# Local attention in another order of steps, with the band mask added by 64x64 tiles

**Profiler page.** The page is one execution under the profiler, slowest core; times in us unless marked ns, Lnnn a source line. Parts: engine busy times, 40 slices in busy tenths (PEclk is TensorE's granted clock), DMA queues, the critical chain, the costliest instruction groups (busy, mean ns, idle before and its releaser), DMA issues. The chain is left out here.

```text
span 1462.3 us, 42159 instructions
## 1 busy us (share of the span) xinstructions
PE 1364.2 (93%) x16630; PEld 962.0 (66%) x16630; DVE 1059.5 (72%) x2489; ACT 944.1 (65%) x2499; POOL 687.0 (47%) x841
## 2 busy tenths in 40 slices
PE   4999999879999998897999999979989999989999
PEld 3677777547776776564677777755556666657776
DVE  4788888578888887574888888857646667656665
ACT  2455555479888887334888888843456776755533
POOL 4454544289888886114788888822112111100000
PEclk9999999999999999899999999989989999999999
DMA  8200000000000000000000000002200000000000
GB/s 230 70 3 4 4 3 3 3 1 4 6 5 5 5 5 5 4 1 1 1 5 5 5 5 5 5 7 60 59 2 2 3 3 3 2 3 8 16 15 22
DMA packets 36436, 21.88 MB, mean 15 GB/s; under 512 B 13149, under 2 KB 35218, under 8 KB 35986
## 3 DMA queue, kind: packets, MB, share of 16 engines
q1 hardware_dynamic: 36242, 19.19, 5.1%
HBM read 12.91 MB, written 2.10 MB: 10 GB/s over the span
## 5 line engine op out<-in xcount | busy, mean ns | idle before, releaser
L1179 ACT ACTIVATE w_prob_l<-w_score_bank_l,w_bias_l,w_inv_norm_l 128x128 f32<-128x128 f32 x512 | 226.1, 471 | 5.6 <-DVE w_bias_l L1041 5.5
L1108 POOL TENSOR_TENSOR w_half_turn_l<-w_raw_l,w_rot_s_l 128x256 f32<-128x256 f32 x256 | 203.9, 826 | 45.1 <-ACT w_raw_l L1151 45.1
L1125 POOL TENSOR_TENSOR w_inv_norm_l<-w_clipped_l,minus_half 128x16 f32<-128x16 f32 x64 | 204.3, 3192 | 5.7 <-ACT w_prob_l L1179 0.6
L1037 DVE TENSOR_REDUCE w_negmax_l<-w_score_bank_l 128x8 f32<-128x1024 f32 x64 | 78.4, 1225 | 81.8 <-PE w_score_bank_l L1274 81.8
L1231 PE MATMUL w_qk_bank_l<-w_qkv,w_hT_l 128*128 128x512 f32 x256 | 124.3, 609 | 10.5 <-DVE w_rot_l L1016 6.9
L322 DVE TENSOR_REDUCE n_negmax<-n_q_low 128x8 f32<-128x1024 f32 x64 | 78.3, 1224 | 47.5 <-PE n_q_low L756 47.3
L1179 ACT ACTIVATION_READ_ACCUMULATOR w_prob_l<-w_score_bank_l,w_bias_l,w_inv_norm_l 128x1 f32 x512 | 112.5, 220 | 0.0
L341 DVE RECIPROCAL n_inv_sum<-n_y_bank 128x128 f32<-128x128 f32 x64 | 61.3, 958 | 69.4 <-PE n_y_bank L838 68.2
L595 ACT ACTIVATE n_prob<-n_q_low 128x512 f32<-128x512 f32 x128 | 72.7, 595 | 50.4 <-PE n_q_bank L816 50.4
L1702 DVE SCALAR_TENSOR_TENSOR x_all<-x_y,x_weight,x_all 128x128 f32<-128x128 f32 x256 | 72.1, 344 | 44.7 <-PE x_y L1812 44.4
L439 POOL TENSOR_SCALAR n_var_eps<-n_mv 128x8 f32<-128x8 f32 (+1 forms) x16 | 3.2, 200 | 206.5 <-DVE n_mv L306 176.7
(11 more groups left out here) (230 smaller groups left out, 4082.2 us busy)
## 6 DMA issues: line engine op xcount, KB each, us to landing
mask<-in_mask SPq DMA_DIRECT2D x4, 512.0 KB, 7.0
out<-x_all SPq DMA_DIRECT2D x8, 256.0 KB, 2.3
before<-z_all SPq DMA_DIRECT2D x16, 127.0 KB
x_all<-in_x SPq DMA_DIRECT2D x3, 512.0 KB, 7.1
ctx_all<-in_ctx SPq DMA_DIRECT2D x3, 512.0 KB, 7.0
w_qkv<-in_L_ffn_wqkv SPq DMA_DIRECT2D x2, 768.0 KB
e_w<-in_L_ffn_w SPq DMA_DIRECT2D x2, 512.0 KB
mask<-neg_mask SPq DMA_DIRECT2D x2, 512.0 KB, 5.4
```

What stands on the lines that cost most here:

```text
L1037: dve.tensor_reduce(negmax[u][:, :], score_bank[:, :].rearrange("p (h k) -> p h k", h=WH), AX.X, ALU.max, negate=True).then_inc(s["max_rea ...
L1108: last = pool.tensor_tensor(half(half_turn, t), half(raw, 1 - t), table, ALU.mult)
L1125: pool.tensor_tensor(inv_norm[u][:, :], clipped[u][:, :], g["minus_half"][:, 0:2 * WH], ALU.pow).then_inc(s["inv_norm_ready"], 1)
L1179: last = act.activation(prob[u][:, slot, :], score_bank[:, slot * P:(slot + 1) * P], ACT.Exp, scale=inv_norm[u][:, head:head + 1], bias=bi ...
```

**Old kernel.**

| | before |
|---|---|
| median of 3 runs | 1457.91 us (1453.72 to 1458.64) |
| profiled execution | 1464.13 us, span 1462.3 us |
| TensorE matmuls busy | 1364.2 us (93%) |
| VectorE busy | 1059.5 us (72%) |
| ScalarE busy | 944.1 us (65%) |
| GpSimd busy | 687.0 us (47%) |
| granted TensorE clock, mean | 0.98 |

**Reference program.**

```python
h = shift_token(x); q, k, v = jnp.split(h @ wqkv, 3, axis=-1)   # 8 heads of 64
q, k = l2norm(q) * qs, l2norm(k) * ksc
q = q * cos * scale + rotate_half(q) * sin * scale
k = k * cos / scale + rotate_half(k) * sin / scale
sim = einsum(8 * q, k); sim = where((i < j) | (i > j + 64), -max, sim)
x = x + (softmax(sim) @ v) @ wo
```

**Change tried.** VectorE takes the cosines from `qk_bank` first, at the head of its slot, and ScalarE's square and then its copy follow; TensorE's next projection waits for the copy in place of the cosines. The half turns of q, and those of k, are one instruction each. The band mask is added by four matmuls of 64x64 (two to a bank, on different quarters of the array) in place of two of 128x128; for the second bank the table's halves are rolled. All engines' slots are reordered.

```diff
-                wait(dve, "square_ready", q)      # cosines
+                wait(dve, "qk_ready", q)
 # VectorE, slot
-                    divide_second(i - 4)
+                    cosines(i - 1)
                     add_sines_of_k(i - 2)
                     row_max(i - 3)
                     take_probT(i - 4)
                     normalise_k(i - 2)
-                    cosines(i - 1)
+                    squared_norms(i - 1)
                     invert_first_sums(i - 3)
                     add_to_z(i - 5)
-                    squared_norms(i - 1)
+                    divide_second(i - 3)
 # GpSimd
                 for a in range(2):
-                    for t in range(2):
...
-                        last = pool.tensor_tensor(half(half_turn, t), half(raw, 1 - t), table, ALU.mult)
+                    halves = lambda buf: buf[u][:, a * IN:(a + 1) * IN].rearrange("p (h t r) -> p h t r", h=WH, t=2)
+                    table = rot_s[:, a, :].rearrange("p (t r) -> p t r", t=2).unsqueeze(1).broadcast_to(
+                        [P, WH, 2, WD // 2])
+                    last = pool.tensor_tensor(halves(half_turn), halves(raw)[:, :, ::-1, :], table, ALU.mult)
 # GpSimd, slot
+                    inverse_norms(i - 2)
                     half_turns(i - 1)
                     divide_first(i - 3)
-                    inverse_norms(i - 1)
 # ScalarE
-                wait(act, "qk_ready", q)          # take_raw
+                wait(act, "cos_done", q)          # take_square
 # ScalarE, slot
-                    take_raw(i - 1)
+                    shift_tokens(i)
                     take_attT(i - 5)
                     take_square(i - 1)
-                    shift_tokens(i)
+                    take_raw(i - 1)
                     take_v(i - 2)
                     exponentials(i - 3, 0)
                     exponentials(i - 3, 1)
                     take_qkT(i - 2)
 # TensorE
-                wait(pe, "cos_done", q - 1)       # project_qk
+                wait(pe, "raw_ready", q - 1)
                 for bank in range(2):
-                    pe.matmul(score_bank[:, 512 * bank:512 * bank + 512], identb,
-                              band.unsqueeze(1).broadcast_to([P, 4, P]), start=True, stop=False,
-                              skip_group_check=True)
+                    for i in range(2):
+                        src, dst = slice(64 * i, 64 * i + 64), slice(64 * ((i + bank) % 2), 64 * ((i + bank) % 2) + 64)
+                        pe.matmul(score_bank[dst, 512 * bank:512 * bank + 512], identb[src, src],
+                                  band[src, bank, :].unsqueeze(1).broadcast_to([64, 4, P]), start=True, stop=False,
+                                  skip_group_check=True)
 # TensorE, slot
                     project_v(i - 2)
                     project_attended(i - 5)
+                    project_qk(i)
+                    transpose_qk(i - 2)
                     times_values(i - 4)
-                    transpose_qk(i - 2)
-                    project_qk(i)
 # constants
-    cb[:, CB["band"]] = band
+    cb[:, CB["band"]] = np.concatenate([band, np.roll(band, -64, 0)], 1)
```

More of the change, by code:

```diff
@@ L61 @@
 _at = 0
-for _name, _n in (("ident", P), ("pick", 4 * P), ("three", P), ("band", P), ("bias", 4 * 3 * P)):
+for _name, _n in (("ident", P), ("pick", 4 * P), ("three", P), ("band", 2 * P), ("bias", 4 * 3 * P)):
     CB[_name] = slice(_at, _at + _n)
@@ L929, in wide_stage @@
         ident, identb = cf[:, CF["ident"]], cb[:, CB["ident"]]
-        band = cb[:, CB["band"]]
+        band = cb[:, CB["band"]].rearrange("p (b k) -> p b k", b=2)
         IN = WH * WD
@@ L1075, in slot @@
                     set_up()
-                if within(i - 4, NSEQ):
-                    divide_second(i - 4)
+                if within(i - 1, NSEQ):
+                    cosines(i - 1)
                 if within(i - 2, NSEQ):
@@ L1091, in slot @@
                     add_to_z(i - 5)
-                if within(i - 1, NSEQ):
-                    squared_norms(i - 1)
+                if within(i - 3, NSEQ):
+                    divide_second(i - 3)
             return slot
@@ L1130, in slot @@
                     pool.wait_ge(s["tables_ready"], layer + 1)
+                if within(i - 2, NSEQ):
+                    inverse_norms(i - 2)
                 if within(i - 1, NSEQ):
@@ L1192, in slot @@
                     act.wait_ge(s["edge_ready"], 3 * layer + 3)
-                if within(i - 1, NSEQ):
-                    take_raw(i - 1)
+                if within(i, NSEQ):
+                    shift_tokens(i)
                 if within(i - 5, NSEQ):
@@ L1198, in slot @@
                     take_square(i - 1)
-                if within(i, NSEQ):
-                    shift_tokens(i)
+                    take_raw(i - 1)
                 if within(i - 2, NSEQ):
@@ L1321, in slot @@
                     project_attended(i - 5)
+                if within(i, NSEQ):
+                    project_qk(i)
+                if within(i - 2, NSEQ):
+                    transpose_qk(i - 2)
                 if within(i - 4, NSEQ):
                     times_values(i - 4)
-                if within(i - 2, NSEQ):
-                    transpose_qk(i - 2)
-                if within(i, NSEQ):
-                    project_qk(i)
             return slot
@@ L1516, in turn_tile @@
                 if q == 0:
-                    given_up(pe, "cos_done")
+                    given_up(pe, "raw_ready")
                 if with_masks and within(q - 6, NSEQ // M):
```

**Predicted.** The prediction took a loop through ScalarE and TensorE, 8.80 us a round, as the bound; a shorter band saving about 0.22 us in each of some 62 full rounds made 14 us, so 1444 us, range 1426 to 1460.

**Effect.** Run time went down by 0.77%.

The changed kernel takes 1447.14 us (median of 9 runs, 1442.91 to 1453.22) against 1459.49 us for the kernel before in the same comparison (9 runs): ratio 0.9923, 95% interval 0.9904 to 0.9943, or 12.4 us less. The profiled execution took 1442.91 us.

What follows compares the result with a forecast made beforehand.

Steps and rivals of the forecast that it cites:

- the term that made it up: Band of four 64x64 matmuls on TensorE: about 0.22 us less for each of some 62 full rounds, 14 us.
- the loop eviction, band, scores, turned probabilities, v, exponentials: Loop through ScalarE and TensorE from one eviction of turned q and k to the next, claimed to set the 8.80 us.
- nothing need be counted for the values' product: TensorE's new order puts this product where TensorE would wait for the eviction; counted as nothing, the loop being the limit.
- the shorter band comes off the time by itself: The band was what shrinks on the path, so its about 0.22 us a round was taken off the time.
- the band's term: From the band's first matmul to the scores on TensorE: 0.53 us falls to about 0.3 us.
- That slower case: Four band matmuls one after another, 1.06 us instead of 0.53, to about 1490 us; chance of slower 0.11.
- the half turns in two instructions only give GpSimd slack: Joining the four half turns of 826 ns saves GpSimd time, and GpSimd already waits.
- TensorE is close behind: TensorE, busy 217.17 us of 220, was said to stand close behind the loop as a limit.
- VectorE's new chain has room: VectorE's second division, cosines, sines, maximum, then the exponentials: about 8.1 us by estimate, below the round.

**Why the time was right and half of the mechanism was not.**

The forecast was 1444 us and the time 1447.14: within the range, and 12.4 us faster for a forecast 14. That the number came so close is in part luck: the term that made it up, the smaller band, brings nothing by itself, and it counted because the change also frees a path that the prediction did not name.

The main cause is two things that need each other, a bias product that GpSimd does not hold and the smaller band. Runs of the kernel before with one or both of them took, for a round (the time from one sequence of a layer to the next):

| | bias product held by GpSimd | bias product free |
|---|---|---|
| band by 128x128 | 8.80 us (kernel before) | 8.71 us (one wait added) |
| band by 64x64 | 8.80 us (the band alone) | 8.52 us (the band and the wait) |

So the round falls by 0.28 us, from 8.80 to 8.52, only with both: VectorE's bias product (0.39 or 0.49 us where it is held, 0.17 where not) must not run into GpSimd's half turns, and then the smaller band takes 0.19 us off what is left. The changed kernel has both: its bias takes 0.17 us, while GpSimd is idle, and its round is 8.52 us. It also has a second way out: its values' product on TensorE starts at 495.69, long behind the copy of the turned probabilities (which ends at 492.73), so that TensorE no longer waits for that copy. No run holds the bias in the changed kernel, so which of the two was needed there is not shown; in the kernel before, the free bias was enough.

- **That the loop eviction, band, scores, turned probabilities, v, exponentials set the round before the change: wrong.** This is the step that failed. With one wait added that kept GpSimd's half turns behind the bias, and nothing else, the round was 8.71 us and the time 0.9969 of the time before (0.9956 to 0.9982). At 8.71 us that loop, or TensorE's own sum of work (busy 219.97 us of 220 in that run), would have held the round. What set 8.80 us was a path through the bias: row maximum, bias, copy of the turned probabilities, and from the copy two ways back. On TensorE it goes on with the values' product (at 488.10, straight behind the copy), turned q and k, projection, band and scores; on VectorE and GpSimd with normalising, cosines, norms, power, half turn, which holds the bias again and has no band on it. So TensorE came to the band 0.17 us behind the end of the eviction (483.35 to 483.52), not straight behind it; in the changed kernel it is 0.05 us.
- **That nothing need be counted for the values' product, which waited for its probabilities, since the loop is the limit: the reason fails.** This wait, and 0.39 us of busy time for a product of 128x8 numbers, were the signs of the path that the prediction missed. Between 420 and 540 us of the kernel before, TensorE's weight loads for that product wait for the copy in nearly every round (total us, times, longest us):

```profile
PEld w_v_bank_l L1297 <- DVE w_probT_l L1065: 3.9, 13, 0.3
```

With the band alone the wait is 5.2 us over 13; with the added wait on GpSimd, with or without the smaller band, and in the changed kernel it is in no list. What the product's move is worth by itself, no run shows.

- **That the shorter band comes off the time by itself: wrong.** With the band by 64x64 tiles alone the kernel before took 0.9997 of its time (0.9979 to 1.0016). The scores came sooner, the bias began sooner under the same half turn, and took 0.49 us in place of 0.39; TensorE came to the band 0.34 us behind the eviction's end in place of 0.17. With the same band and the added wait the round was 8.52 us and the ratio 0.9925 (0.9900 to 0.9951), the whole gain of the change without any of its reordering.
- **The size of the band's term: right.** Forecast 0.53 to about 0.3 us, measured 0.34; four matmuls of 512 columns on quarters of the array ran side by side, since one after another at 0.27 us they would have taken over a microsecond. That slower case did not come.
- **That the half turns in two instructions only give GpSimd slack: wrong for the old order, right for the new.** Put alone into the kernel before, they made it slower, 1.0125 (1.0106 to 1.0145): a longer half turn held the bias for 0.80 us and the round went to 9.20 us. In the changed kernel they run beside no bias.
- **That TensorE is close behind: right, and closer than said.** In the changed kernel ScalarE's loop and TensorE's work stand together at 8.52 us. With one of four chunks of the output projection left out the round was 8.51 us; with ScalarE's copy of v cut from 0.60 to 0.39 us it was 8.52.
- **That VectorE's new chain has room: right.** It waits for the exponentials in each round, 15.8 us over 14.

Why the bias waits: it reads two operands from SBUF, and so do GpSimd's half turns; in the kernel before it ended at 486.91 us where the half turn ahead of it ended at 486.84, with the band alone at 486.35 behind 486.30. The Trainium skill says it so, in "SBUF — State Buffer", section Who interferes with whom: a VectorE instruction with two SBUF inputs contends with a GpSimd instruction that reads SBUF, and the second one to start is blocked until the first is done. For half turns the traces here agree. For the power they do not: VectorE's addition of the sines, two SBUF inputs as well, took 0.70 us from 483.35 in the middle of a power that ran from 482.97 for 3.23 us; the measurement decides there.

What stays open: which part of the reordering the changed kernel needed; the changed kernel with the full-size band put back, which had rounds of 8.71 us in its trace, but a timed ratio of 1.0014 (1.0001 to 1.0027), 5 us or more above what its rounds promise; and some 5 of the 17 us that the changed kernel's rounds promise, which are not in its median.

**What to carry to other kernels.**

Look in the rows for instructions that take longer than their size, since a hold by another engine counts as busy time: here the list of waits showed it only one step on, as TensorE's wait for the copy behind the held product. A small VectorE product with two SBUF inputs on the path should not be due while GpSimd is in products like these half turns. Walk every cycle of the round, not only the first one whose durations add up to it, for a path shortened on one cycle gives nothing while another stands at the same length. Such a hold can cost less to remove than a reordering: here one wait on the engine with slack, together with the smaller band, made the kernel faster by as much as the whole change.

**What the runs showed of the hardware that was not expected.**

- A 128x8 product on VectorE took 0.17 us alone, and 0.39, 0.49 and 0.80 us when GpSimd was in a half turn; each time it ended 0.04 to 0.07 us behind where that half turn's end lies by the rows.
- The hold goes both ways. In the kernel before, GpSimd's fourth half turn began at 488.20, while VectorE normalised k (487.96 to 488.80), and took 1.19 us; the three before it took 0.72 to 0.73 us each.
- VectorE's copy out of PSUM took 1.21 to 1.22 us beside GpSimd's half turns, so it was not held.
- Behind the turned tokens, a full-size transposition, the 64x64 band began 0.21 us later where the full-size band began 0.10 us later, in the same order of steps; of the 0.19 us that the band saved there, 0.11 went back. In the changed order, where the band's start follows the eviction's end, either size began 0.25 us behind.
- GpSimd's power took 3.23 us on 16 columns (2.91 in the changed kernel) and 2.02 us on 8.
